# Moving the side steps of a convolution, attention and experts kernel: own banks for the last image, other places for an image's closing steps, a later fourth group, and scores over 128 rows

**Trace summary.** One profiled execution on the slowest core, in us unless ns is written; L12 is line 12 of the kernel. 1 busy time (PEld: TensorE's weight loads), 2 busy tenths in 40 slices (PEclk: granted clock), 3 DMA queues, 4 the chain that ended last, 5 costly groups with the idle time before them and its releaser, 6 DMA issues. The chain is left out here.

```text
span 2028.4 us, 34094 instructions
## 1 busy us (share of the span) xinstructions
PE 1843.8 (91%) x12221; PEld 1309.3 (65%) x12221; DVE 1284.1 (63%) x3959; ACT 1010.1 (50%) x1810; POOL 867.7 (43%) x1329
## 2 busy tenths in 40 slices
PE   5999999977999999999999848899999999999996
PEld 3666666652444444444444327798889998889985
DVE  3566666646887778887878866655555555455553
ACT  1455555532666666666666624444554445444440
POOL 2455555544444434444444421354444444444531
PEclk9999999976999999999999958899999999999997
DMA  2266666674545444445454320243333333332366
GB/s 69 83 211 210 209 210 210 210 247 148 134 126 157 138 132 131 137 139 147 125 145 137 97 96 12 37 88 68 71 66 63 66 67 75 64 84 42 48 164 215
DMA packets 181696, 247.41 MB, mean 122 GB/s; under 512 B 29197, under 2 KB 144406, under 8 KB 175383
## 3 DMA queue, kind: packets, MB, share of 16 engines
q1 hardware_dynamic: 155604, 210.74, 33.8%
q0 software_dynamic: 24576, 33.57, 10.1%
q10 hardware_dynamic: 1348, 0.93, 0.1%
HBM read 127.20 MB, written 117.44 MB: 121 GB/s over the span
## 5 line engine op out<-in xcount | busy, mean ns | idle before, releaser
L1171 DVE CUSTOM_DVE_ANT_0 sums_seen<-s_ps,future 128x512 bf16<-128x512 f32 (+3 forms) x1024 | 449.2, 486 | 123.7 <-PE s_ps L936 122.2
L1130 ACT ACTIVATE prob<-s_ps 128x512 f32<-128x512 f32 x640 | 366.3, 599 | 245.2 <-PE s_ps L952 245.1
L1337 POOL TENSOR_SCALAR_AFFINE_SELECT prob<-prob 128x256 f32<-128x256 f32 (+1 forms) x640 | 230.3, 361 | 377.1 <-ACT prob L1130 368.5
L1549 PE MATMUL out_ps<-w_part,h_part 128*128 128x256 f32 x3072 | 368.8, 281 | 13.9 <-DVE out_part L1723 13.5
L1493 POOL DMA_INDIRECT acc<-out,rows x128 | 201.9, 1578 | 404.6 <-DVE out L1726 395.2
L1533 PE MATMUL h_ps<-exT_part,w_part 128*128 128x512 f32 x1536 | 364.1, 397 | 9.2 <-DVE exT_part L1676 9.2
L1549 PEld LDWEIGHTS out_ps<-w_part,h_part 128*128 128x128 f32 x3072 | 360.7, 191 | 15.8 <-DVE out_part L1723 15.2
L1601 ACT ACTIVATE h_raw<-h_ps,b 128x512 f32<-128x512 f32 x256 | 176.5, 690 | 324.9 <-issue 213.4
L1533 PEld LDWEIGHTS h_ps<-exT_part,w_part 128*128 128x128 f32 x1536 | 290.1, 191 | 72.1 <-DVE exT_part L1676 9.8
L1700 DVE TENSOR_TENSOR h_part<-h_raw,h_part 128x512 fp32r<-128x512 f32 x256 | 176.5, 692 | 186.0 <-ACT h_part L1601 185.5
L936 PE MATMUL s_ps<-k_stack,q_stack 96*128 96x512 bf16 (+3 forms) x1024 | 252.9, 309 | 17.7 <-PEq L298 10.0
(11 more groups left out here) (196 smaller groups left out, 2358.6 us busy)
## 6 DMA issues: line engine op xcount, KB each, us to landing
qk_dram<-qk_parts SPq DMA_DIRECT2D x64, 384.0 KB, 3.4
q_stack<-qk_dram SPq DMA_DIRECT2D x32, 768.0 KB, 6.0
k_stack<-qk_dram SPq DMA_DIRECT2D x32, 768.0 KB, 8.4
qk_dram<-qk_parts SPq DMA_DIRECT2D x64, 256.0 KB, 3.4
v_dram<-v_out SPq DMA_DIRECT2D x16, 1024.0 KB, 5.9
v<-v_dram SPq DMA_DIRECT2D x16, 1024.0 KB, 5.7
w_raw<-in_W SPq DMA_DIRECT2D x16, 1024.0 KB, 6.0
x_in<-in_x SPq DMA_DIRECT2D x16, 512.0 KB, 6.7
```

The costliest lines, as they stand in the source:

```text
L1130: nc.scalar.activation(prob[:, j % SLOTS, f, :], s2_ps[:, (j * FILLS + f) % 2, :], ACT.Exp, scale=DK ** -0.5).then_inc(s.e_done, 1)
L1171: last = nc.vector.tensor_tensor_reduce(spare[2 * bank + n][:, 0:size], s1_ps[:, bank, col:col + size], keep.future[:, N - size:N], 1.0, M ...
L1337: nc.gpsimd.affine_select(out=block, in_=block, compare_op=ALU.is_ge, fill=0.0, base=0, pattern=[[0, len(cols)], [1, P]][2 - len(block.sha ...
L1549: mm = pe.matmul(out_ps[:, i % 2, 0:C], h1[g % 2][a][:, f, i * P:(i + 1) * P], w2[c][:, f, :], start=(f == 0 and j == 0), stop=(f == FB - ...
```

**Timings so far.**

| what | value |
|---|---|
| three runs, us | 2022.87, 2027.61, 2029.29 (median 2027.61) |
| the profiled execution: own time, span, us | 2030.19, 2028.4 |
| busy share of the span | PE 91%, PEld 65%, DVE 63%, ACT 50%, POOL 43% |
| 45 to 430 us, projection: PE busy, granted clock | 370.46 us of 385, 0.98 |
| 430 to 1157 us, attention | 656.36 us of 727, 0.97 |
| 1157 to 1200 us, end of the last image | 21.51 us of 43, 0.66 |
| 1200 to 1323 us, start of the experts | 93.78 us of 123, 0.83 |
| 1323 to 2028 us, the other experts | 675.53 us of 705, 0.98 |

**Computes.**

```python
# 1: non-local convolution block, 64 inner channels, softmax over 512 places
attn = softmax(einsum('bno,bom->bnm', theta, phi))
x = BN(w_w @ (attn @ g)) + x
t = tokens(x)                                   # (16, 512, 256)
# 2: causal attention, 16 heads of 16, on layer norm of t
t = t + attention(ln(t))
# 3: 8 experts; each takes the best 128 tokens of every image by its gate
u = ln(t);  S = softmax(u @ Wg.T);  G, I = top_k(S per expert, 128)
t = t + scatter_add(I, G * (gelu(u[I] @ W1 + b1) @ W2 + b2))
```

**Patch.**

1. `phi_low` gets 128 rows, the lower 64 set to zero once by DVE; the matmul of line 418 then runs over all 128 rows of theta.
2. The tables of attention's closing steps get other places.
3. For the last image, the two turns and the two halves of the output product write into banks of the score tiles (`s1_ps`, `s2_ps`) instead of `back_ps`, without the waits between them; in `end` the turns of the last image's attended rows stand ahead of the gates of the image before; the picks are spread otherwise.
4. In expert 0, `tokens` of group 1 stands within the first product of group 0; the second product of group 1 stands ahead of the turn of the picks; group 2 is finished ahead of group 3's tokens; DVE's picks, `cut_w2` and `cut_w1` move with that, and POOL scatters group 1 ahead of the gather of group 3.

```diff
-                    pe.matmul(conv_ps[:, t, :], th[slot][0:CI, t * P:(t + 1) * P], ph_low[slot][:, :],
+                    pe.matmul(conv_ps[:, t, :], th[slot][:, t * P:(t + 1) * P], ph_low[slot][:, :],
                               start=False, stop=True).then_inc(s.s_done, 1)
...
-    TURN_ATTENDED, READ_ATTENDED = ((3, 2), (3, 4)), ((3, 3), (4, 0))
-    BACK = ((4, 1), (4, 4), (5, 3), (6, 0))
...
+    TURN_ATTENDED, READ_ATTENDED = ((4, 0), (4, 3)), ((4, 1), (4, 4))
+    BACK = ((5, 1), (5, 3), (6, 1), (6, 3))
...
+        def half_ps(b, k):
+            return s1_ps[:, k, :] if b == B - 1 else back_ps[:, :]
+        def y_ps(b, half):
+            return s2_ps[:, half, :].rearrange("p (t c) -> p t c", c=C) if b == B - 1 else y_back
...
                 turn_values(B - 1, QUADS - 1)
-                gates(B - 2)
-                turn_gates(B - 2)
+                turn_normed(B - 2, 1)
                 for k in range(KC):
                     turn_attended(B - 1, 1, k)
+                gates(B - 2)
                 for t in range(NB):
                     project_back(B - 1, t)
+                turn_gates(B - 2)
...
             def group(e, slot, turn, g, left):
-                if left > 0:
-                    first(*following(e, slot, turn, g))
-                if e == 0 and g == LATE - 2:
+                if (e, g) == (0, LATE - 2):
+                    first(0, slot, turn, g + 1)
+                    second(0, slot, g)
                     pe.wait_ge(s.max_step, 2 * ROUNDS + 1)
...
+                elif (e, g) == (0, LATE - 1):
+                    second(0, slot, g)
+                    tokens(0, slot, turn, LATE)
+                    first(0, slot, turn, LATE)
                     tokens(*following(e, slot, turn, g, 2))
...
+                    hidden(0, slot, turn, LATE)
                     tokens(*following(e, slot, turn, g, 2))
                     cut_w1(e + 1)
```

More of the change, by code:

```diff
@@ L303, in project @@
         ph = [m.sb(f"phi_stack{i}", [P, N], F32R) for i in range(XS)]
-        ph_low = [m.sb(f"phi_low{i}", [CI, N], F32R) for i in range(XS)]
+        ph_low = [m.sb(f"phi_low{i}", [P, N], F32R) for i in range(XS)]
         g = [m.sb(f"g{i}", [P, NB, CI]) for i in range(XS)]
@@ L680, in step @@
                     values(b - 1, 1)
+            for low in ph_low:
+                nc.vector.memset(low[CI:P, :].bitcast(F32), 0.0)
             theta_phi(0, 0)
@@ L1269, in end @@
                 normalise(B - 1, 1, QUADS - 1)
-                pick(10)
-                for f in range(len(GATES)):
-                    gates(B - 2, f)
-                    if f == 0:
-                        pick(11)
-                pick(12)
-                for i in range(len(RESIDUAL)):
-                    residual(B - 1, i)
-                for r in range(13, ROUNDS):
+                for r in (10, 11):
+                    pick(r)
+                for i in range(2):
+                    residual(B - 1, i)
+                gates(B - 2, 0)
+                for i in range(2, len(RESIDUAL)):
+                    residual(B - 1, i)
+                for f in range(1, len(GATES)):
+                    gates(B - 2, f)
+                for r in range(12, ROUNDS):
                     pick(r)
@@ L1498, in group @@
             def group(e, slot, turn, g, left):
-                if left > 1:
-                    gather(*following(e, slot, turn, g, 2))
-                scatter(e, slot, g)
+                if (e, g) == (0, LATE - 2):
+                    scatter(e, slot, g)
+                    gather(0, slot, turn, LATE)
+                else:
+                    if left > 1:
+                        gather(*following(e, slot, turn, g, 2))
+                    scatter(e, slot, g)
             gather(0, 0, 1, 0)
@@ L1535, in first @@
                     mm.then_inc(s.h_done, 1)
+                    if e == 0 and g == 0 and f == FB // 2 - 1:
+                        tokens(0, 0, 1, 1)
                     if isinstance(e, int) and e == E - 1 and g == GROUPS - 1 and f % 2:
@@ L1551, in second @@
                     mm.then_inc(s.f2_done, 1)
-                    if e == 0 and g == LATE - 2 and i == G - 2:
-                        tokens(0, 0, 1, LATE)
                     if isinstance(e, int) and e == E - 1 and g == GROUPS - 2:
@@ L1569, in group @@
             def group(e, slot, turn, g, left):
[L1570 to L1572 removed]
+                if (e, g) == (0, LATE - 2):
+                    first(0, slot, turn, g + 1)
+                    second(0, slot, g)
                     pe.wait_ge(s.max_step, 2 * ROUNDS + 1)
[L1574 removed]
+                    pe.wait_ge(s.out_step, G * (g + 1))
                     turn_picked(pe, keep, REST, out_ps[:, 0, 0:REST], out_ps[:, 0, P:P + REST], s.routed_out)
                     pe.wait_ge(s.rowT_ready, 2)
[L1577 removed]
+                elif (e, g) == (0, LATE - 1):
+                    second(0, slot, g)
+                    tokens(0, slot, turn, LATE)
+                    first(0, slot, turn, LATE)
                     tokens(*following(e, slot, turn, g, 2))
[L1579 removed]
+                else:
+                    if left > 0:
+                        first(*following(e, slot, turn, g))
+                    if left > 1:
+                        tokens(*following(e, slot, turn, g, 2))
+                    second(e, slot, g)
             tokens(0, 0, 1, 0)
             first(0, 0, 1, 0)
[L1583 removed]
             experts(group)(pe)
@@ L1736, in group @@
                 following_expert = not isinstance(e, int) or e < E - 1
-                if left > 0:
-                    hidden(*following(e, slot, turn, g))
-                if e == 0 and g == LATE - 2:
+                if (e, g) == (0, LATE - 2):
+                    hidden(0, slot, turn, g + 1)
+                    outputs(0, slot, g)
                     route_rest()
-                elif left > 1:
+                elif (e, g) == (0, LATE - 1):
+                    outputs(0, slot, g)
+                    tokens(0, slot, turn, LATE)
+                    hidden(0, slot, turn, LATE)
                     tokens(*following(e, slot, turn, g, 2))
-                if g == GROUPS - 2 and following_expert:
                     cut_w1(e + 1)
-                outputs(e, slot, g)
+                else:
+                    if left > 0:
+                        hidden(*following(e, slot, turn, g))
+                    if left > 1:
+                        tokens(*following(e, slot, turn, g, 2))
+                    if g == GROUPS - 2 and following_expert:
+                        cut_w1(e + 1)
+                    outputs(e, slot, g)
                 if g == GROUPS - 1 and following_expert:
```

77 lines of the change are left out of this document (37 added, 40 removed).

**Forecast.** PE was taken as the bound nearly everywhere. Terms of 8.5 + 24 + 4.5 + 1.5 = 38.5 us, from a median of 2027.6, gave 1989 us, with a range from 1966 to 2008.

**Effect.** Faster: a run takes 2.2% less time than it did.

The changed kernel takes 1983.35 us, the median of 4 runs (1981.02 to 1983.81); the kernel before takes 2025.89 (4 runs, 2022.87 to 2029.29). The ratio is 0.9784, with a 95% interval from 0.977 to 0.9799: 43.8 us faster (40.7 to 46.6). The forecast was 1989 with a range from 1966 to 2008, and 38.5 us.

The account below looks back on a forecast made before the run.

Parts of the forecast that it names:

- padded rows: Projection: score products at near 0.25 us instead of 0.43; ACT's exponentials gain 0.53 us per image, 8.5 in all.
- tables: Attention: five of PE's seven waits per image go, others grow or come; net 1.76 us per image, 24 over 14.
- last image's end: Attention's end: own banks and new order remove PE's waits, 4.9 us, less 0.4 for DVE's picks: 4.5 us.
- expert 0: Expert 0: expert 1 starts 5.2 us earlier, less 2.8 for the lower clock and 0.9 for picks: 1.5 us.
- With the 0.16 of each 3.36: Attention: five removed waits, 2.56 us idle plus 0.16 each for empty pipes, give 3.36 us per image.
- back come 1.6: Attention: new or longer waits cost 0.4 (maxima), 0.15 (`ln_u`), 0.55 (third product) and 0.5 (`prob`), 1.6 us per image.
- the worked chain of 1.75 us: Attention, third product at (6,1): DVE needs 1.75 us from the tile of (5,4) through its sum; PE's wait taken as 0.55.
- The slower rival: Attention: third product waits in DVE's queue, 5.5 us per image instead of 1.6; 2043 us in all; chance 0.04.
- I take 2.3 off: Expert 0: PE's 5.54 us wait for the picks ahead of the route shrinks by 2.3 us.
- The padding rival: Projection: padded rows bring nothing; 30 us gained instead of 38.5, 1997.6 us; chance 0.08.
- the one of a clock low through expert 1's whole first product: Expert 1's first product wholly at the lower clock: 11.2 us more instead of 2.8, 1997.5 us; chance 0.10.
- the one of no new waits: Attention: the old waits go and none comes, 47 us instead of 24, 1966 us; chance 0.08.

Follow-up runs that it names:

- e_picks: Changed kernel with two of DVE's picks moved earlier, before expert 0's group 0 tokens and first hidden parts: 1981.58 us, ratio 0.9777 to the kernel before.
- e_turn: Changed kernel with attention's first turn of the norm and all that follows from it, gate product included, one place later: image 40.86 us against 41.18.
- c_grouped: Kernel before, with each conv tile's four 128-row score products first and the four 64-row ones behind them: 2033.19 us, beside 2024.57 unchanged.

**Why the prediction came out, and where its steps were off.**

The time lay in the range, and the four parts were each right in sign and order. The sizes:

| step | forecast, us | part alone, us | by its own trace |
|---|---|---|---|
| padded rows | 8.5 | 10.7 (8.3 to 13.4) | 0.75 per image; forecast 0.53 |
| tables | 24 | 20.5 (17.6 to 23.5) | 1.52 per image; forecast 1.76 |
| last image's end | 4.5 | 7.3 (4.7 to 9.9) | stage 6.9 shorter |
| expert 0 | 1.5 | 3.6 (1.8 to 5.5) | 2.9 in the changed kernel |

**Padded rows.** The mechanism held: alternation costs, ACT is the limit, PE's wait moves with it. The term left out the first pair, whose earlier end moves all four exponentials by 0.17 us, and counted 0.18 per gap where 0.197 came back, (2.57 - 1.98) / 3.

**Tables.** "With the 0.16 of each 3.36" held to the hundredth, and "back come 1.6" came to 1.5: 0.24 for `mx` with the products behind it, 0.10 for `ln_u`, 0.34 for `t`, 0.63 for `prob` and 0.19 at a place that the forecast didn't have. In the list the same waits are 1.38 us in all, so whoever counts the list alone finds half of them. By the gaps the waits are 4.54 - 2.68 = 1.86 per image shorter, 0.1 more than forecast. What failed in this step is that the step counted waits alone and put the price of the new places on PE's own work at nothing: the gate product costs 0.24 more between score products, and 0.24 is what an image fell short of the forecast (1.52 against 1.76). That the two agree so well is chance, as the 0.1 and the last 0.08, between 1.86 - 0.24 and 1.54, which stay open, cancel. The wait for `t` came where the step put it, smaller, since DVE was earlier than the worked chain of 1.75 us or PE later, by the 0.19 ahead of it. The slower rival needed 4.8 us of new waits; there were 1.5.

**Last image.** Two terms were left out: in the earlier trace rows the gate product was followed by a wait of 0.39 and a turn of 0.48 that also stood ahead of the attended rows, and the first product with the output weights waited for the second copy, 0.67; in the changed kernel none of them stands ahead. With these 1.5 the step comes to 6.0.

**Expert 0.** Idle time and clock ahead of expert 1 were forecast to 0.2 us. The route was to come 1.8 us earlier and comes 4.0 earlier, 68.60 us behind the first turn of the tokens (1234.28 - 1165.68) instead of 72.59 (1283.57 - 1210.98). Two terms of that sum were off, in opposite directions. "I take 2.3 off" failed: 0.3 of the picks' wait went, and `e_picks` shows that DVE's last picks hold the rest. And the second product of group 0 takes 10.98 us instead of 15.18, 4.2 where the step counted the 2.31 of its wait alone: before, the half behind that wait also ran 7.33 us where 48 such products take 5.7 at the full clock. The first two products save 9.6 us (24.91 instead of 34.53) where 8.5 were counted, the tokens of group 0 the last 0.8. Behind the route 1.1 us are lost, 0.3 by the forecast. (The forecast's 1282.6 is the start of the second product behind the route; the route itself is at 1283.57 - 1.8 = 1281.8. The sum behind it uses 1282.6 in the first sense, so it holds.)

The padding rival (0), the one of a clock low through expert 1's whole first product (8.4 more) and the one of no new waits are out. That the sum of 38.5 came near 43.8 is in part that one term was too large where three were too small.

**What to carry to other kernels.**

A product that uses other rows of the array than its neighbours was paid here at every change, 0.19 us each, and padding with zeros was cheaper than the smaller product; before counting the gain, look which engine takes the results. When a step gets another place, look at its new neighbours too: the gate product cost 0.24 us more between products of another form, and no list of waits shows that. On an engine whose products overlap, count waits from start to start against the pace: the list leaves out what the tail of the product ahead covers, and a wait that has left the list may still be there, as 0.45 of 0.55 us were in `e_turn`. Idle time that was moved rather than filled was paid a second time here, in the clock of the product behind it: 5.92 us of idle time, then 2.96 us.

**What the runs showed of the hardware that was not expected.**

The start of the program differs by 3.0 us (72.64 to 75.61 at the same product) between executions of kernels with the same code up to there, so single profiles of two kernels compare only stage by stage. And in `c_grouped` images of the same work, with the same 1.87 us of idle time on PE, took 25.30 or 26.85 us, as the granted clock was 1.00 or 0.94.
